# Row maxima of attention scores handled per half of the queries, with scoring 15 steps ahead instead of 24

## The chip, the core and the metric

The kernel runs on one core of one Trainium2 chip. Time is the device time of one execution in microseconds (us). The engines named are PE (TensorE, matrix products and turns), DVE (VectorE), ACT (ScalarE), POOL (GpSimd) and SP (SyncE, which here only issues DMAs and waits).

## What is computed

The reference is one block: a layer norm, 16-head attention with ALiBi bias over 1024 positions for 4 sequences, a mixture of experts (2 of 8) on the same normed input, and a gate.

```python
xn = _layernorm(x)                                   # x: (4, 1024, 128)
q, k, v = split(xn @ Wqkv + bqkv)                    # 16 heads of 8
scores = einsum('bqhd,bkhd->bhqk', q, k) / sqrt(8) - slope[h] * abs(q_pos - k_pos)
probs = softmax(scores, axis=-1)
s = einsum('bhqk,bkhd->bqhd', probs, v) @ Wout + bout
g = silu(moe_ffn(xn) + xn)                           # layer norm, top 2 of 8 experts, 128 -> 512 -> 128
out = x + s * g
```

## The kernel before

The prologue (layer norms, projections, and the split of q and k into three bfloat16 parts in DRAM) ends at about 70 us. Attention then runs in 256 **steps**: 4 batches x 4 groups of 4 heads x 2 halves of the queries x 8 key tiles of 128. Sixteen steps make a group, eight a half of its queries, 64 a batch; step 8 of a group is the first of its second half.

Every score is computed twice. The **transposed scores** (keys on the partitions, `score_pair_t`, L1367 and L1376) are what ACT exponentiates (L849, two instructions of 1024 columns a step) and PE then multiplies by the values (`weigh_values`, L1413). ACT can't subtract a maximum per query there, since the queries lie along the columns, so the negated maximum, split into three bfloat16 parts, is three more rows of the product's operand `qf`. To know it, the **maxima scores** (queries on the partitions, `score_pair`, L1345 and L1354) are computed first, and DVE takes each 512-column bank's maximum (L1096): four banks a step, in a ring of three PSUM banks (`S_RING`). They run `AHEAD_STEPS` = 24 steps ahead of the transposed scores. The first 48 units (a unit is one head by 128 queries, two banks) are scored before step 0, where nothing else runs on the core (`first_scores` L1320, reduced by L1106 over two banks or by L1096). Correspondingly the last 24 steps of the last batch have no maxima scores; there PE does the output projections (L1428, L1430).

A group's maxima take this way, once in 16 steps: DVE joins the halves into `row_max` (`whole_max`, L1111); PE turns that (`spread_max`, L1384, in one bank of the ring, at step 9 of the group before); ACT copies it out twice (L832, L833); POOL makes the three parts (`split_maxima`, L678, L680, L682); SP writes them to `max_dram` (L542), waits for that, and reads them back into `qf` with four DMAs (L547). PE waits for these before the first transposed scores of the group. A turn of the weighed outputs (L1392, read by ACT at L841) takes one more bank of the ring at every eighth step.

SP works strictly in the order written: in each group the loads of the features (L508, L509) and the values (L512) of a later group, as soon as their buffer is free, and then the maxima of the next group (`load_maxima`). After batch 0 it also loads the expert weights (L570, L572). Before the last batch it loads what the experts have written, eight DMAs of 512 KB (L596), and within that batch it loads x again (`load_again`, L553). POOL zeroes the experts' slots within batch 0 (L650, L652), and issues indirect DMAs within batches 1 and 2 (L662, L671). The experts run between step 0 and step 1 of the last batch, from about 657 to 807 us.

Of the kernel before, what the change touches and what calls it, by code (L numbers as in the profile page):

```python
# [154 lines left out]
def gated_attention_moe(nc, x, Wqkv, bqkv, Wout, bout, gate_w, w1, b1, w2, b2, gamma, beta,  # L155
                        query_bias_rows, key_bias_rows, slope_diag, ahead, earlier, identity,
                        places, counting, out):
    with ExitStack() as ctx:
# [10 lines left out]
        max_dram = nc.dram_tensor("max_dram", (2, 3, GH, L), BF16, kind="Internal").ap()  # L169
# [39 lines left out]
        row_max = sb("row_max", [P, GH, KT])  # L209
        neg_max = sb("neg_max", [GH * KT, P])  # L210
        max_parts = sb("max_parts", [GH * KT, 3, P], BF16)
# [121 lines left out]
        BATCH_FILLS = HG * (2 * UNITS + 1 + 2)  # L333
        MOE_AT = B - 1
        MAXIMA_AT = 9
# [4 lines left out]
        def score_bank(k):  # L340
            return S_BANK + k % S_RING
# [51 lines left out]
        PROJECT_AT[STEPS - 4] = ("turn", B - 1, 0)  # L393
        PROJECT_AT[STEPS - 3] = ("multiply", B - 1, 0)
# [83 lines left out]
        def _(sp):  # L478
# [60 lines left out]
            def load_maxima(hg, group):  # L539

                sp.wait_ge(parts_ready, group + 1)
                sp.dma_start(max_dram[hg % 2].rearrange("r h (t q) -> (h t) r q", q=P), max_parts[:]).then_inc(max_out, 16)  # L542
                sp.wait_ge(max_out, 16 * group + 16)
                for half in range(2):
                    row = 64 * half + MAX_ROW
                    for v in (AFTER, BEFORE):
                        sp.dma_start(qf[row:row + 3, hg, :, v],  # L547
                                     max_dram[hg % 2].rearrange("r (s e) q -> e r s q", e=2)[half]).then_inc(max_in[hg], 16)
# [18 lines left out]

            load_maxima(0, 0)
# [40 lines left out]
        def _(pool):  # L609
# [84 lines left out]
            def attention_step(b, n, plan, last=False):  # L694

                at = n % STEPS
                hg, j = divmod(at, GSTEPS)
                if output_at(at - 1, b == 0 and n == 1):
                    normalise(2 * ((b + n // STEPS) * HG + hg) + j // KT - 1)
                if maxima_at(at, last):  # L700
                    split_maxima(b * HG + hg + 1, act_read(b, plan, plan.at[n, "maxima"]))
# [79 lines left out]
        def _(act):  # L781
# [44 lines left out]
            def spread_maxima(b, plan, k, group, bank):  # L826

                act.wait_ge(s_ps, b * BATCH_FILLS + k + 1)
                if not (isinstance(group, int) and group == 0):
                    act.wait_ge(parts_ready, group)  # L830
                    act.wait_ge(max_out, 16 * group)
                nc.scalar.activation(neg_max[:], ps[0:GH * KT, bank, 0:P], ACT.Identity, scale=-1.0)  # L832
                nc.scalar.activation(max_parts[:, 0, :], ps[0:GH * KT, bank, 0:P], ACT.Identity, scale=-1.0).then_inc(e_free, 1)  # L833
# [24 lines left out]
            def attention_step(b, n, plan, last=False):  # L858
# [10 lines left out]
                if (n, "maxima") in plan.at:  # L869
                    spread_maxima(b, plan, plan.at[n, "maxima"], b * HG + hg + 1, score_bank(plan.at[n, "maxima"]))  # L870
# [43 lines left out]
        def _(dve):  # L914
# [193 lines left out]
            def whole_max(hg):  # L1108

                halves = half_max[:, hg % 2].rearrange("p (t h) c -> p h t c", h=GH)  # L1110
                tt(row_max[:], halves[:, :, :, 0], halves[:, :, :, 1], ALU.max).then_inc(max_ready, 1)  # L1111
# [36 lines left out]
            def attention_step(b, n, plan, first=False, last=False, routing=False):  # L1148
# [38 lines left out]
                if row_max_at(at, last):  # L1187
                    dve.wait_ge(e_free, b * BATCH_READS[1] + plan.reads[plan.at[n, "score0"]][1])
                    dve.wait_ge(s_free, dve_read(b, plan, plan.at[n, "score3"]))
                    whole_max(pair[0])  # L1190
# [4 lines left out]
            for n, u in enumerate(first_units):  # L1195
# [3 lines left out]
                if n == UNITS - 1:  # L1199
                    dve.wait_ge(s_free, 2 * UNITS)  # L1200
                    whole_max(0)
# [46 lines left out]
        def _(pe):  # L1248
# [132 lines left out]
            def spread_max(group, bank):  # L1381

                pe.wait_ge(max_ready, group + 1)
                turn(ps[0:GH * KT, bank, 0:P], row_max[:].rearrange("p h t -> p (h t)"), ident[:]).then_inc(s_ps, 1)  # L1384
# [48 lines left out]
            def attention_step(b, n, plan, first=False, last=False, routing=False):  # L1433
# [9 lines left out]
                if more and (at + 1) % GSTEPS == 0:  # L1443
                    pe.wait_ge(max_in[nxt[0]], 16 * 4 * (b + (n + 1) // STEPS + 1))
# [12 lines left out]
                if maxima_at(at, last):  # L1457
                    k = plan.at[n, "maxima"]
                    wait_bank(b, plan, k)
                    spread_max(b * HG + hg + 1, score_bank(k))  # L1460
# [109 lines left out]
```

## Time and profile before

| | us |
|---|---|
| median of 3 runs (lowest, highest) | 979.12 (978.02, 981.88) |
| the profiled execution: its own time | 976.06 |
| the profiled execution: span from first to last instruction | 974.2 |
| first maxima scores, to the first transposed scores | 69.8 to 125.2 |
| a full step of batches 0 to 3, most of them | 2.55 |
| a step without maxima scores or projection, mean | about 2.1 |

The engines' busy shares over the span are PE 91%, DVE 84%, ACT 68% and POOL 34%. These are averages over stages with different limits. The stages are best told apart by the start of `weigh_values`, which occurs once in every step: the distance between two of them is the length of a step.

### The profile page before, as it was taken

What the parts mean: (1) busy time and instruction counts of PE and PEld (TensorE: products, weight loads), DVE (VectorE), ACT (ScalarE), POOL (GpSimd) and SP (SyncE); (2) the same over time, 40 slices, a digit from 0 to 9 for tenths busy, and PEclk for the clock granted to TensorE, in tenths of its full rate; (3) what the DMA queues carried; (4) which work ended last, traced back from release to release, by engine and by line L of the source; (5) the groups of instructions that cost most, each with busy time, mean ns of one, the idle gap of its engine ahead of it and who ended that gap; (6) DMA issues with size and microseconds to landing.
All of it is one profiled execution on the core that took longest, in us unless ns stands there. A gap on an engine that the chain in (4) does not pass through costs nothing.

```text
span 974.2 us, 24194 instructions
## 1 busy us (share of the span) xinstructions
PE 886.2 (91%) x9354; PEld 453.7 (47%) x9355; DVE 818.1 (84%) x1609; ACT 659.1 (68%) x988; POOL 327.7 (34%) x346
## 2 busy tenths in 40 slices
PE   3879699979989999999999999998999999999996
PEld 2664333333424343433424333348999993434343
DVE  7989989988999999999999999996665658999333
ACT  6740057767777777778777777775555558888984
POOL 4760000100000344433367750003444443666300
PEclk9785579999999999999999999999999999999999
DMA  8699610843035440404123040321222218301011
GB/s 201 216 291 326 108 17 4 254 7 60 6 59 172 86 91 29 92 29 82 51 36 55 12 63 5 60 18 59 62 65 65 65 53 204 84 3 47 4 45 44
DMA packets 73379, 78.62 MB, mean 81 GB/s; under 512 B 19825, under 2 KB 52646, under 8 KB 73046
## 3 DMA queue, kind: packets, MB, share of 16 engines
q1 hardware_dynamic: 64472, 59.41, 27.1%
q0 software_dynamic: 8464, 17.58, 6.1%
q8 instruction: 68, 1.11, 0.6%
q14 instruction: 29, 0.24, 0.1%
q10 hardware_dynamic: 346, 0.28, 0.1%
HBM read 44.60 MB, written 32.65 MB: 79 GB/s over the span
## 4 chain that ended last, share of the span: by engine, by line
PE 56%; DVE 35%; issue 5%; DMA 2%; ACT 2%; SPq 0%; POOL 0%; DVEq 0%; ACTq 0%
DVE half_max L1096 26%; PE ps L1413 20%; PE ps L1345 13%; PE ps L1506 7%; PE ps L1515 6%; DVE xn L940 2%; PE ps L1354 2%; PE ps L1392 2%; PE ps L1367 2%; ACT work L849 1%; DVE half_max L1106 1%; DVE stats L926 1%; PE ps L1320 1%; DMA max_dram<-max_parts 1%; PE ps L1499 1%
## 5 line engine op out<-in xcount | busy, mean ns | idle before, releaser
L1096 DVE TENSOR_REDUCE half_max<-ps 128x1 f32<-128x512 f32 x948 | 592.0, 683 | 39.3 <-PE ps L1354 21.3
L849 ACT ACTIVATE work<-ps 128x1024 f32<-128x1024 f32 x512 | 495.9, 1021 | 151.6 <-PE ps L1376 88.9
L1345 PE MATMUL ps<-kf,qf 60*128 60x512 bf16 (+4 forms) x1392 | 258.1, 313 | 33.4 <-DVE half_max L1096 21.3
L1413 PE MATMUL ps<-work,vg 128*32 128x512 f32 x2048 | 274.6, 608 | 0.8 <-ACT work L849 0.8
L1345 PEld LDWEIGHTS ps<-kf,qf 60*128 60x128 bf16 x1392 | 71.0, 93 | 297.3 <-DVE half_max L1096 270.0
L1367 PE MATMUL ps<-qf,kf 63*128 63x512 bf16 (+4 forms) x1536 | 175.1, 307 | 5.2 <-DMA qf<-max_dram 3.3
L691 POOL TENSOR_TENSOR attn<-out_cols,recip 128x128 f32<-128x128 f32 x31 | 12.9, 417 | 395.8 <-DVE recip L1124 395.7
L900 ACT ACTIVATE work<-ps,bias_cols 128x128 f32<-128x128 f32 x284 | 81.2, 368 | 64.2 <-PE ps L1506 64.2
L720 POOL DMA_INDIRECT token_y<-slot_out,slot_homes x71 | 68.3, 962 | 98.9 <-DVE slot_out L1230 96.2
L1376 PE MATMUL ps<-ahead_sb,diag 64*128 64x64 f16 x1536 | 80.5, 190 | 0.0
L1506 PE MATMUL ps<-work 128*128 128x128 f32 x568 | 76.5, 278 | 1.7 <-DVE work L1215 1.7
L1367 PEld LDWEIGHTS ps<-qf,kf 63*128 63x128 bf16 x1536 | 64.7, 95 | 27.2 <-ACT work L849 7.7
L1515 PE MATMUL ps<-w_sb,work 128*128 x568 | 75.1, 275 | 0.5 <-ACT work L900 0.5
L1376 PEld LDWEIGHTS ps<-ahead_sb,diag 64*128 64x128 f16 x1536 | 69.2, 95 | 11.6 <-issue 0.2
L1506 PEld LDWEIGHTS ps<-work 128*128 128x128 f32 x568 | 69.0, 192 | 3.6 <-DVE work L1215 3.0
L1515 PEld LDWEIGHTS ps<-w_sb,work 128*128 128x128 f32 x568 | 69.1, 192 | 0.7 <-issue 0.7
L662 POOL DMA_INDIRECT slot_x<-xn,slot_ids x64 | 62.2, 972 | 18.6 <-issue 18.6
L671 POOL DMA_INDIRECT slot_home<-homes,slot_ids x64 | 61.8, 965 | 18.9 <-issue 18.9
L1354 PE MATMUL ps<-ahead_sb,diag 64*128 64x64 f16 x928 | 63.6, 190 | 0.0
L1413 PEld LDWEIGHTS ps<-work,vg 128*32 128x32 f32 x2048 | 40.5, 108 | 39.2 <-issue 29.4
L1354 PEld LDWEIGHTS ps<-ahead_sb,diag 64*128 64x128 f16 x928 | 52.7, 96 | 11.5 <-issue 0.2
L1228 DVE TENSOR_TENSOR slot_out<-ps,b_bc 128x128 f32<-128x128 f32 x71 | 20.6, 291 | 38.9 <-PE ps L1515 38.8
(158 smaller groups left out, 712.8 us busy)
## 6 DMA issues: line engine op xcount, KB each, us to landing
qf<-q_dram SPq DMA_DIRECT2D x64, 192.0 KB
kf<-k_dram SPq DMA_DIRECT2D x32, 192.0 KB
slot_x<-picked POOLq DMA_DIRECT2D x1, 4608.0 KB, 18.3
slot_in<-slot_x SPq DMA_DIRECT2D x71, 64.0 KB, 1.7
xn<-in_L_attn_x SPq DMA_DIRECT2D x8, 512.0 KB, 5.0
vg<-v_dram SPq DMA_DIRECT2D x16, 236.0 KB, 7.4
v_dram<-work POOLq DMA_DIRECT2D x3, 944.0 KB, 8.6
w_sb<-in_L_ffn_w SPq DMA_DIRECT2D x1, 2048.0 KB, 9.5
```

The source lines that it names most:

```text
L662: nc.gpsimd.indirect_dma_start(slot_x, bass.IndirectOffsetOnAxis(ap=slot_ids[:, c, t:t + 1], axis=0), xn2[:, t * D:(t + 1) * D], None).the ...
L720: nc.gpsimd.indirect_dma_start(token_y, bass.IndirectOffsetOnAxis(ap=slot_homes[:, n, 0:1], axis=0), slot_out[:, n % PLACES], None).then_i ...
L849: nc.scalar.activation(probs[:, at % SLOTS, 2 * pair:2 * pair + 2, :].rearrange("p h q -> p (h q)"), ps[:, 2 * pair:2 * pair + 2, :].rearr ...
L900: last = nc.scalar.activation(hidden[:, i % PLACES, c * P:(c + 1) * P], ps[:, i % 2, c * P:(c + 1) * P], ACT.Gelu, bias=bias_cols[:, bass. ...
L1096: reduce(half_max[:, hg % 2, qt * GH + h, half:half + 1], ps[:, bank, :], AX.X, ALU.max).then_inc(s_free, 1)
L1345: m = mm(bank[:, a - first:z - first], qf[rows, hg, pair, BEFORE if past else AFTER, qt * P:(qt + 1) * P], kf[rows, hg, pair, a:z], start= ...
L1354: m = mm(ps[:, score_bank(k + i), at:at + ROW], diag[rows_of(h, ROW), (hg * GH + h) // 2, 0, u, :], ahead_sb[rows_of(h, ROW), u, :], start ...
L1367: i = mm(ps[:, h, a - first:z - first], kf[rows, hg, pair, kt * P:(kt + 1) * P], qf[rows, hg, pair, AFTER if past else BEFORE, a:z], start ...
L1376: i = mm(ps[:, h, at + u * ROW:at + (u + 1) * ROW], diag[rows_of(h, ROW), (hg * GH + h) // 2, n, u, :], ahead_sb[rows_of(h, ROW), 2 * n + ...
L1413: i = mm(ps[32 * h:32 * h + 32, O_BANK, :], vg[:, hg, col:col + 32], probs[:, at % SLOTS, h, :], start=kt == 0, stop=kt == KT - 1)
L1506: last = mm(ps[:, i % 2, c * P:(c + 1) * P], w1_tile[:, i % 2, c * P:(c + 1) * P], slot_t[:, i % 2, :], start=True, stop=True)
L1515: last = mm(ps[:, 2 + i % 2, 0:D], hidden[:, i % PLACES, c * P:(c + 1) * P], w2_sb[:, bass.ds(e * (CH * D) + c * D, D)], start=c == 0, sto ...
```

## The change

The maxima of a group are handled in two halves of four query tiles each: `row_max` is 128x16 instead of 128x32, the turn gives 16 rows instead of 32, and the write and the four reads carry half the columns each. Each half is turned, split, written and read on its own, so that these come twice in a group. Half number `m` (two per group, counted through all batches) is joined at steps 0 and 8 of a group (it was 7) and turned at steps 2 and 10 (it was 9), for the transposed scores that begin six steps later; PE waits for them at each half instead of at each group. `AHEAD_STEPS` becomes 15 instead of 24: 30 units are scored before step 0 instead of 48, and the last 15 steps are free of maxima scores instead of the last 24. The projections in the free steps begin one step later (49). In the last batch the loads of x are spread over the maxima loads.

```diff
-        AHEAD_STEPS = GSTEPS + 8
+        HALF_UNITS = UNITS // 2
+        AHEAD_STEPS = GSTEPS - 1
         AHEAD_UNITS = 2 * AHEAD_STEPS
-        FIRST_SPREAD = UNITS + 1
+        FIRST_SPREAD = HALF_UNITS + 1
...
-        MAXIMA_AT = 9
+        MAXIMA_AT = 2
...
-            return step % GSTEPS == MAXIMA_AT and not (last and step // GSTEPS == HG - 1)
+            return step % KT == MAXIMA_AT and not (last and step >= FREE_AT + MAXIMA_AT)
...
-            return step % GSTEPS == 2 * GSTEPS - AHEAD_STEPS - 1 and not (last and step // GSTEPS == HG - 1)
+            return step % KT == 0 and not (last and step >= FREE_AT)
...
-                PROJECT_AT[FREE_AT + 8 + 4 * b + c] = ("turn", b, c)
-                PROJECT_AT[FREE_AT + 10 + 4 * b + c] = ("multiply", b, c)
+                PROJECT_AT[FREE_AT + 4 * b + c] = ("turn", b, c)
+                PROJECT_AT[FREE_AT + 2 + 4 * b + c] = ("multiply", b, c)
...
+                    m = 2 * (b * HG + hg) + 1
+                    load_maxima(m)
+                    if last and hg in (1, 2):
+                        load_again(2 * hg - 1)
                     if not (last and hg == HG - 1):
-                        load_maxima((hg + 1) % HG, b * HG + hg + 1)
+                        load_maxima(m + 1)
                     if last and hg < 2:
                         load_again(2 * hg)
-                        load_again(2 * hg + 1)
...
-                if more and (at + 1) % GSTEPS == 0:
-                    pe.wait_ge(max_in[nxt[0]], 16 * 4 * (b + (n + 1) // STEPS + 1))
+                if more and (at + 1) % KT == 0:
+                    pe.wait_ge(max_in[nxt[0]], 16 * 4 * (2 * (b + (n + 1) // STEPS) + nxt[1] + 1))
```

In the order of the instructions this shows at three places. On DVE, from the last copy of the prologue to the reductions of step 0, before:

```order
L1027 COPY attn<-ps 128x256
L1106 TENSOR_REDUCE half_max<-ps 128x2 x32
L1111 TENSOR_TENSOR row_max<-half_max 128x32
L1106 TENSOR_REDUCE half_max<-ps 128x2 x3
L1096 TENSOR_REDUCE half_max<-ps 128x1 x2
L1106 TENSOR_REDUCE half_max<-ps 128x2 x3
L1096 TENSOR_REDUCE half_max<-ps 128x1 x24
```

and on DVE at the same place in the changed program:

```order
L1032 COPY attn<-ps 128x256
L1111 TENSOR_REDUCE half_max<-ps 128x2 x16
L1117 TENSOR_TENSOR row_max<-half_max 128x16
L1111 TENSOR_REDUCE half_max<-ps 128x2 x3
L1101 TENSOR_REDUCE half_max<-ps 128x1 x2
L1111 TENSOR_REDUCE half_max<-ps 128x2 x2
L1101 TENSOR_REDUCE half_max<-ps 128x1 x20
L1117 TENSOR_TENSOR row_max<-half_max 128x16
```

The first join comes after 16 units instead of 32, fewer units follow it, and the next join comes already at step 0.

On SP, from the last loads of what the experts wrote into the last batch, before:

```order
L596 DMA w_sb<-token_y 128x8x128
L508 DMA qf<-q_dram 48x2x1024 x2
L509 DMA kf<-k_dram 48x2x1024
L508 DMA qf<-q_dram 48x2x1024 x2
L509 DMA kf<-k_dram 48x2x1024
L512 DMA vg<-v_dram 128x472
L542 DMA max_dram<-max_parts 32x3x128
L547 DMA qf<-max_dram 3x2x1024 x4
L553 DMA xn<-in_L_attn_x 128x8x128 x2
```

and on SP there in the changed program:

```order
L601 DMA w_sb<-token_y 128x8x128
L509 DMA qf<-q_dram 48x2x1024 x2
L510 DMA kf<-k_dram 48x2x1024
L509 DMA qf<-q_dram 48x2x1024 x2
L510 DMA kf<-k_dram 48x2x1024
L513 DMA vg<-v_dram 128x472
L544 DMA max_dram<-max_parts 16x3x128
L549 DMA qf<-max_dram 3x2x512 x4
L544 DMA max_dram<-max_parts 16x3x128
L549 DMA qf<-max_dram 3x2x512 x4
L555 DMA xn<-in_L_attn_x 128x8x128
```

The place in the row is the same, but what stands there belongs to step 2 of the batch and not to step 9, and a second pair follows.

On SP from batch 0 into batch 1, around the loads of the expert weights, before:

```order
L542 DMA max_dram<-max_parts 32x3x128
L547 DMA qf<-max_dram 3x2x1024 x4
L570 DMA w_sb<-in_L_ffn_w 128x8x512
L572 DMA w_sb<-in_L_ffn_w 128x32x128
L508 DMA qf<-q_dram 48x2x1024 x2
L509 DMA kf<-k_dram 48x2x1024
```

and in the changed program:

```order
L544 DMA max_dram<-max_parts 16x3x128
L549 DMA qf<-max_dram 3x2x512 x4
L575 DMA w_sb<-in_L_ffn_w 128x8x512
L577 DMA w_sb<-in_L_ffn_w 128x32x128
L509 DMA qf<-q_dram 48x2x1024 x2
L510 DMA kf<-k_dram 48x2x1024
L509 DMA qf<-q_dram 48x2x1024 x2
L510 DMA kf<-k_dram 48x2x1024
L513 DMA vg<-v_dram 128x472
L544 DMA max_dram<-max_parts 16x3x128
```

The weights are issued after the maxima of step 58 instead of step 57, and the next maxima on the queue are those of step 2 of batch 1.

## Rows read from the trace of the kernel before

**Rows 1.** The profile page, costliest groups: busy and mean, then idle before and releaser.

```profile
L1345 PEld LDWEIGHTS ps<-kf,qf 60*128 60x128 bf16 x1392 | 71.0, 93 | 297.3 <-DVE half_max L1096 270.0
...
L671 POOL DMA_INDIRECT slot_home<-homes,slot_ids x64 | 61.8, 965 | 18.9 <-issue 18.9
```

**Rows 2.** PE in order of time, batch 2, steps 39 to 43: start us, duration.

```profile
588.67 1.07 PE L1413 MATMUL ps<-work,vg 128*32 128x512 f32 x8
591.29 1.06 PE L1413 MATMUL ps<-work,vg 128*32 128x512 f32 x8
594.42 1.07 PE L1413 MATMUL ps<-work,vg 128*32 128x512 f32 x8
...
595.85 0.28 PE L1384 MATMUL ps<-ident,row_max 128*32 128x128 f32 x1
...
597.57 1.07 PE L1413 MATMUL ps<-work,vg 128*32 128x512 f32 x8
...
600.12 1.07 PE L1413 MATMUL ps<-work,vg 128*32 128x512 f32 x8
```

**Rows 3.** DVE in order of time, first maxima scores: start us, duration.

```profile
71.05 36.28 DVE L1106 TENSOR_REDUCE half_max<-ps 128x2 f32<-128x1024 f32 x32 [1.32 <-PE ps L1320]
107.37 0.22 DVE L1111 TENSOR_TENSOR row_max<-half_max 128x32 f32<-128x32 f32 x1
```

**Rows 4.** PE in order of time, first maxima turned, first transposed scores.

```profile
107.73 0.37 PE L1384 MATMUL ps<-ident,row_max 128*32 128x128 f32 x1 [2.53 <-DVE row_max L1111]
...
125.16 0.81 PE L1367 MATMUL ps<-qf,kf 63*128 63x64 bf16 x4
```

**Rows 5.** SP's DMA issues in order of time, before step 0.

```profile
98.03 0.42 SPq L512 DMA_DIRECT2D vg<-v_dram  x1
109.99 0.30 SPq L542 DMA_DIRECT2D max_dram<-max_parts  x1
111.44 3.46 SPq L547 DMA_DIRECT2D qf<-max_dram  x4
```

**Rows 6.** Windows: length, busy time per engine, then PEclk, DMA share, GB/s.

```profile
104.00:108.50 4.50, 1.89 (x13) 0.78 (x14) 4.46 (x5) 0.36 (x2) 0.00 (x0) 0.50 0.64 112
108.50:110.00 1.50, 1.50 (x18) 0.79 (x14) 0.94 (x2) 0.06 (x1) 1.11 (x3) 0.50 0.00 0
...
327.00:331.00 4.00, 3.87 (x41) 1.16 (x42) 3.93 (x7) 3.15 (x4) 1.94 (x2) 1.00 0.16 54
```

**Rows 7.** SP's DMA issues around the zeroing of the slots, batch 0.

```profile
203.50 0.30 SPq L542 DMA_DIRECT2D max_dram<-max_parts  x1
214.04 2.89 SPq L547 DMA_DIRECT2D qf<-max_dram  x4
```

**Rows 8.** PE in order of time, batch 0, first transposed scores of group 2, then weighing.

```profile
218.53 0.39 PE L1367 MATMUL ps<-qf,kf 63*128 63x64 bf16 x4 [3.26 <-DMA qf<-max_dram]
...
220.24 1.93 PE L1413 MATMUL ps<-work,vg 128*32 128x512 f32 x8
```

**Rows 9.** PE in order of time, batch 1: weighing of step 6.

```profile
329.61 1.07 PE L1413 MATMUL ps<-work,vg 128*32 128x512 f32 x8
```

**Rows 10.** PE in order of time, last batch: weighing of steps 1 and 6.

```profile
807.08 1.07 PE L1413 MATMUL ps<-work,vg 128*32 128x512 f32 x8
...
819.83 1.07 PE L1413 MATMUL ps<-work,vg 128*32 128x512 f32 x8
```

**Rows 11.** SP's DMA issues, last batch: values, maxima written, maxima read.

```profile
824.86 0.43 SPq L512 DMA_DIRECT2D vg<-v_dram  x1
831.66 0.30 SPq L542 DMA_DIRECT2D max_dram<-max_parts  x1
834.66 2.92 SPq L547 DMA_DIRECT2D qf<-max_dram  x4
```

**Rows 12.** PE in order of time, last batch: weighing of steps 40 and 48, free steps.

```profile
909.33 1.07 PE L1413 MATMUL ps<-work,vg 128*32 128x512 f32 x8
...
925.96 1.07 PE L1413 MATMUL ps<-work,vg 128*32 128x512 f32 x8
```

More of the change, by code:

```diff
@@ L390, in gated_attention_moe @@
             for c in range(2):
[L391 to L394 removed]
+                PROJECT_AT[FREE_AT + 4 * b + c] = ("turn", b, c)
+                PROJECT_AT[FREE_AT + 2 + 4 * b + c] = ("multiply", b, c)
+        PROJECT_AT[STEPS - 3] = ("turn", B - 1, 0)
+        PROJECT_AT[STEPS - 2] = ("multiply", B - 1, 0)
         def gate_at(step, last):
@@ L537, in _, with load_maxima @@
             load_values(0, 2)
[L539 to L543, printed above, removed]
+            def load_maxima(m):
+                hg, cols = m // 2 % HG, slice(m % 2 * HALF, (m % 2 + 1) * HALF)
+                sp.wait_ge(parts_ready, m + 1)
+                sp.dma_start(max_dram[hg % 2, m % 2].rearrange("r h (t q) -> (h t) r q", q=P), max_parts[:]).then_inc(max_out, 16)
+                sp.wait_ge(max_out, 16 * m + 16)
                 for half in range(2):
@@ L546, in load_maxima @@
                     for v in (AFTER, BEFORE):
-                        sp.dma_start(qf[row:row + 3, hg, :, v],
-                                     max_dram[hg % 2].rearrange("r (s e) q -> e r s q", e=2)[half]).then_inc(max_in[hg], 16)
+                        sp.dma_start(qf[row:row + 3, hg, :, v, cols],
+                                     max_dram[hg % 2, m % 2].rearrange("r (s e) q -> e r s q", e=2)[half]).then_inc(max_in[hg], 16)
             def load_again(b):
@@ L700, in attention_step @@
                 if maxima_at(at, last):
-                    split_maxima(b * HG + hg + 1, act_read(b, plan, plan.at[n, "maxima"]))
+                    split_maxima((b * STEPS + n) // KT + 1, act_read(b, plan, plan.at[n, "maxima"]))
             split_maxima(0, 1)
@@ L831, in spread_maxima @@
                     act.wait_ge(max_out, 16 * group)
-                nc.scalar.activation(neg_max[:], ps[0:GH * KT, bank, 0:P], ACT.Identity, scale=-1.0)
-                nc.scalar.activation(max_parts[:, 0, :], ps[0:GH * KT, bank, 0:P], ACT.Identity, scale=-1.0).then_inc(e_free, 1)
+                nc.scalar.activation(neg_max[:], ps[0:GH * KT // 2, bank, 0:P], ACT.Identity, scale=-1.0)
+                nc.scalar.activation(max_parts[:, 0, :], ps[0:GH * KT // 2, bank, 0:P], ACT.Identity, scale=-1.0).then_inc(e_free, 1)
             def take_outputs(b, k, nth, half):
@@ L869, in attention_step @@
                 if (n, "maxima") in plan.at:
-                    spread_maxima(b, plan, plan.at[n, "maxima"], b * HG + hg + 1, score_bank(plan.at[n, "maxima"]))
+                    spread_maxima(b, plan, plan.at[n, "maxima"], step // KT + 1, score_bank(plan.at[n, "maxima"]))
                 gate = gate_at(at, last)
@@ L1189, in attention_step @@
                     dve.wait_ge(s_free, dve_read(b, plan, plan.at[n, "score3"]))
-                    whole_max(pair[0])
+                    whole_max((b * STEPS + n) // KT + 1)
             router = choose()
@@ L1383, in spread_max @@
                 pe.wait_ge(max_ready, group + 1)
-                turn(ps[0:GH * KT, bank, 0:P], row_max[:].rearrange("p h t -> p (h t)"), ident[:]).then_inc(s_ps, 1)
+                turn(ps[0:GH * KT // 2, bank, 0:P], row_max[:].rearrange("p h t -> p (h t)"), ident[:]).then_inc(s_ps, 1)
             def turn_output(half, b, plan, k, nth):
@@ L1459, in attention_step @@
                     wait_bank(b, plan, k)
-                    spread_max(b * HG + hg + 1, score_bank(k))
+                    spread_max(step // KT + 1, score_bank(k))
                 for what, seq, c in project_at(at, last):
```

23 lines of the change are left out of this document (12 added, 11 removed).

## The prediction

> **What bounds the kernel now.** I first looked at the page's costliest groups, for who waits for whom. PE's weight loads for the maxima scores sat idle for 297.3 us, 270.0 of them until a reduction on DVE had freed a bank of the ring [rows 1]: in the full steps DVE's reductions and the ring of three banks set the pace. Then I read the step lengths off the starts of the weighing on PE. A plain step takes 600.12 - 597.57 = 2.55 us. A step with a turn of outputs takes 594.42 - 591.29 = 3.13, and one with a turn of maxima 597.57 - 594.42 = 3.15 [rows 2]. So a bank that ACT and not DVE reads costs the ring 0.6 us, about the time of one reduction. The steps free of maxima scores take (925.96 - 909.33) / 8 = 2.08 us, with one turn of outputs and one of maxima among them [rows 12]; there ACT and PE set the pace. Third, the stretch before step 0 is DVE's alone: 32 units in 36.28 us, 1.13 each [rows 3]. Last, I followed each delivery of maxima through PE, SP and PE again, since every one is a wait that can end last.
>
> **A delivery's length.** From the turn to the write's issue it takes 109.99 - 107.73 = 2.26 us [rows 4, 5]; from there to the reads 1.45 with the rings empty [rows 5]; from the first read's issue to the first transposed score 218.53 - 214.04 = 4.49 [rows 7, 8]. Together 8.2 us. The halved transfers have as many DMAs, so I take no gain from their size.
>
> **Its new margin.** The turn stands 1.43 us behind the start of the weighing of its step [rows 2]. It is needed by the transposed scores of the step six later, which start some 1.2 us behind the weighing four steps after the turn's (1.07 of weighing, then a pair of scores). That is 3.15 + 3 x 2.55 + 1.2 - 1.43 = 10.6 us; before it was one plain step more, 13.1. The spare time is 2.4 us instead of 4.9. Where something else stands in the rings or on POOL, it is gone, and now PE, with all behind it, waits at twice as many places.
>
> **The terms, against the profiled execution's 976.06 us.**
>
> *Before step 0.* 18 units fewer: 16 of them before the join at 1.134 and two behind it at about 1.2 (estimate), 20.6 us. The join would be at 71.05 + 16 x 1.134 = 89.2, and the first transposed scores, at 125.16 before, at 104.6. But SP is busy until 98.03 + 0.42 = 98.45 with the features and values of group 2 [rows 5], and the rings still carry them until about 108.5: the DMA share is 0.64 from 104.0 to 108.5, and 0.00 after [rows 4, 6]. The write of the first maxima now goes into these rings at 98.45. If it lands behind what is there, the reads are issued at about 108.7 and PE goes on at 113.2 to 113.6: 8.8 us of waiting. Gain 11.8 us; bounds 20.6 (it passes the others) and 10.
>
> *The bank of the turn.* In full steps there were 14 turns of maxima; now there are 30, one of them in the tail's term below. 15 x 0.60 = +9.0 us. The spread: 0.3 each, if the place two steps behind the turn of outputs suits the ring better, to 0.75; 4.5 to 11.
>
> *The join.* 16 more on DVE. One is 0.22 us long [rows 3]; the step that held it was 591.29 - 588.67 = 2.62 instead of 2.55 [rows 2]. I take 0.12, +1.9; bounds 0 and 3.5. PE's and ACT's smaller turn and copies are in the 0.60; POOL's three operations have idle time around them except in batch 2.
>
> *Zeroing, batch 0.* Here the write of maxima at 203.50 let the reads go only at 214.04, 10.5 us instead of 1.45 [rows 7], behind POOL's zeroing of the slots, whose small packets took that long; PE then idled 3.3 us. The zeroing is written behind POOL's work for step 24, so POOL issues it once it has passed its wait before that: before the normalising after step 16, now the splitting of step 18. That ends 3.13 + 2.55 + 1.43 + 2.26 = 9.4 us behind the weighing of step 16, the normalising about 5 behind it (estimate from the same rows): 4.4 us later. The delivery then ends at 218.53 + 4.4 = 222.9, while PE wants it at 218.53 - 3.26 + 0.7 (more joins and an earlier turn) = 216.0: a wait of 7.0, +3.7. Bounds 0 and 7.
>
> *Batch 1, step 8.* The expert weights are issued behind the maxima of step 58 instead of 57, 3.1 us later. The rings were nearly free at 327 [rows 6], now at 330.1; the write of step 2's maxima, issued at 329.61 - 4 x 2.55 + 1.43 + 2.26 = 323.1 [rows 9], lands then, and the delivery ends at 334.6. PE wants it at 329.61 + 0.6 + 1.2 = 331.4 [rows 9]. +3.2; bounds 0 and 7.
>
> *Batch 2.* An indirect DMA holds POOL for (61.8 + 18.9) / 64 = 1.26 us [rows 1], and 16 fall into eight steps of 21.6 us: 20.2, and with a normalising of 0.4 and a splitting of 1.3 (three operations of 0.4, 0.3 and 0.4 and their waits) 21.9. POOL falls behind, so splittings start up to 2 us late, with packets of these DMAs in the rings. Four deliveries have 2.4 us to spare. +5; bounds 0 and 10.
>
> *Last batch, step 8.* The largest term. SP issues loads until 824.86 + 0.43 = 825.3 [rows 11]: the experts' results, then features and values. The maxima of step 2 stand behind these. The write of step 9, issued at 831.66, let the reads go at 834.66, so the rings were not free until then. The write will be issued at 825.3 and land no earlier, the reads go at 834.7, and PE has the maxima at 834.66 + 4.49 = 839.15. It wants them at 819.83 + 0.6 + 1.2 = 821.6 [rows 10]. +17.5; bounds 9.6 (write and reads pass all others: 825.3 + 5.94 = 831.2) and 19.
>
> *The clock after a wait.* After the 3.3 us of idle time PE ran at half clock: one weighing took 1.93 instead of 1.07 us [rows 2, 8], and a step is then some 1.3 us longer. One such step at the zeroing exists already. I take 0.5 more there, 1 in batch 1 and 2.5 in the last batch: +4; bounds 1 and 9.
>
> *The tail.* Steps 40 to 48 of the last batch become full: 6 plain at 2.55, two with outputs at 3.13, one with maxima at 3.15, 24.7 us for 9 x 2.08 = 18.7. The projections keep their number but have one free step less: 0.5. +6.5; bounds 5 and 8. The loads of x come later within the last batch and POOL's additions with them; PE's wait for ACT's gates behind that would be under 1 us, and I put it at nothing.
>
> Sum: -11.8 + 9.0 + 1.9 + 3.7 + 3.2 + 5.0 + 17.5 + 4.0 + 6.5 = +39.0, thus 1015.1 for a profiled execution. The median of the timed runs was 3.1 above the profiled one, so the forecast is 1018.1; I write 1018.
>
> **A rule weighed against it.** The write at 203.50 waited 10.5 us though it is small and POOL's transfers go through another queue [rows 7]. The Trainium skill, page "DMA: Bandwidth & Descriptors", section "Queues, rings and completion order", says that a DMA engine takes turns between queues packet by packet; by that alone a small write would pass a large one of another queue, and in the zeroing term the bound 0 would hold. The same section says that the semaphore of a DMA only counts once every earlier write of that DMA engine is done, across its queues; by this rule, the trace agrees, the write is held up as measured. For transfers of one queue it says that descriptors start in ring order, which would put the waits before step 0 and in the last batch where the sum has them.
>
> **Rivals.** *The transfers don't queue.* A write of a few KB lands in 1.45 us whatever stands in the rings. For it: the packets of the maxima are small and each DMA engine has few of them. Against it: 10.5 and 3.0 us for the same write at two busy places [rows 7, 11]. Then 20.6 are gained at the start, nothing is lost at the zeroing and in batch 1, 1 in batch 2, and in the last batch 9.6, since SP itself is late, and 1.5 of clock: -20.6 + 9.0 + 1.9 + 1.0 + 11.1 + 6.5 = +8.9, 988.
>
> *Faster.* The ring hides the maxima's bank. A turn at step 9 follows directly on the turn of outputs at step 8; at step 2 or 10 a plain step lies between, and DVE could have caught up so that the bank costs nothing; this with the transfers passing each other, and SP free early. Then -20.6 + 6.5 = -14, 965. It decides once all waits and banks together stay under 14 us; the last batch alone has 9.6 to 17.5 of them, so this is unlikely.
>
> *Deliveries late throughout.* In every group features and values are loaded just before the maxima of step 2. If that load ends 2 us later than the write is issued, each first-half delivery is late, some 12 places at 1 to 2 us and half-clock steps behind them: +15 more, 1033. For it: spare time is only 2.4 us. Against it: the loads start with the group and the write some 9 us behind.
>
> **Chances.** Forecast 0.77, transfers don't queue 0.10, late throughout 0.10, faster 0.03. The forecast's own bounds, not all at one end, give about 1004 to 1030. The range 1000 to 1034 leaves out the 988 case, the faster one, and the ends. About 0.5% (4.9 us) is what a measurement of this kernel can tell from no change: faster by more 0.03, within it 0.02, slower by more 0.95.
>
> **What would show it.** The first transposed scores at about 113.4 with a wait for the maxima's DMA before them, and 104.6 if the first term is wrong. Steps 2 and 10 of a group at 3.15 us. Waits of PE for the maxima's reads: about 9 us at the start, 7 in batch 0, 3 in batch 1, some of 1 to 3 in batch 2, 17 to 18 after the experts, about 40 in all, none in plain groups. PEclk below 1.00 behind the long ones. Free steps only from step 49 on. It is wrong if these waits sum to under 15 us, or if a group of batch 1 that waits for no delivery is longer by over 1.5 us.

## The result

The changed kernel takes 1022.54 us (median of 4 runs, 1018.05 to 1025.62), the kernel before 978.61 beside it: ratio 1.0443, 95% interval [1.0414, 1.0473]. The profiled execution took 1018.05 us, 42.0 more than the 976.06 of before, where the sum of the prediction has 39.0. A "plain" step or group below is one without a wait; all step lengths are distances between the starts of two weighings.

From the profile page after, the two groups that answer to [rows 1], and between them the products of the transposed scores; then their line on the page before, then the view of the waits after for the same wait (us in total, times, longest):

```profile
L1351 PEld LDWEIGHTS ps<-kf,qf 60*128 60x128 bf16 x1446 | 74.9, 94 | 313.5 <-DVE half_max L1101 273.4
L1373 PE MATMUL ps<-qf,kf 63*128 63x512 bf16 (+4 forms) x1536 | 175.7, 310 | 43.1 <-DMA qf<-max_dram 41.2
...
L676 POOL DMA_INDIRECT slot_home<-homes,slot_ids x64 | 62.1, 971 | 18.4 <-issue 18.4
```
```profile
L1367 PE MATMUL ps<-qf,kf 63*128 63x512 bf16 (+4 forms) x1536 | 175.1, 307 | 5.2 <-DMA qf<-max_dram 3.3
```
```profile
PE ps L1373 <- DMA qf<-max_dram: 41.2, 9, 17.4
```

The pace of a full step is still set by DVE and the ring (273.4 us for 270.0). New is the 41.2 us for which PE waited for maxima, at nine places. Before, it waited for them at one place for some length, 3.26 us [rows 8].

PE in order of time, steps 32 to 37 of batch 2 (start, duration), the weighing of each step and the turn of maxima in step 34:

```profile
579.73 1.07 PE L1419 MATMUL ps<-work,vg 128*32 128x512 f32 x8
582.94 1.07 PE L1419 MATMUL ps<-work,vg 128*32 128x512 f32 x8
585.73 1.07 PE L1419 MATMUL ps<-work,vg 128*32 128x512 f32 x8
587.16 0.28 PE L1390 MATMUL ps<-ident,row_max 128*16 128x128 f32 x1
588.88 1.06 PE L1419 MATMUL ps<-work,vg 128*32 128x512 f32 x8
591.43 1.06 PE L1419 MATMUL ps<-work,vg 128*32 128x512 f32 x8
```

The step with the turn takes 588.88 - 585.73 = 3.15 and a plain one 2.55, as before [rows 2]. The step behind the outputs' turn takes 585.73 - 582.94 = 2.79. All 16 steps together take 43.66 us in a group that waits for no delivery, and 42.57 before.

The first delivery. SP's issues (start, duration), and PE at the first transposed scores and the first weighing:

```profile
97.08 0.42 SPq L513 DMA_DIRECT2D vg<-v_dram  x1
97.55 0.43 SPq L544 DMA_DIRECT2D max_dram<-max_parts  x1
107.86 3.48 SPq L549 DMA_DIRECT2D qf<-max_dram  x4
```
```profile
112.78 0.61 PE L1373 MATMUL ps<-qf,kf 63*128 63x64 bf16 x4 [9.48 <-DMA qf<-max_dram]
117.50 1.93 PE L1419 MATMUL ps<-work,vg 128*32 128x512 f32 x8
```

The write was issued 0.05 us behind the values' load and let the reads go 10.3 us later, where it had taken 1.45 with empty rings [rows 5].

The last batch: the last of the experts' results, then the maxima of step 2, then PE, then two windows (length, busy times, PEclk, DMA share, GB/s):

```profile
832.21 2.63 SPq L601 DMA_DIRECT2D w_sb<-token_y  x1
...
839.44 0.43 SPq L513 DMA_DIRECT2D vg<-v_dram  x1
839.92 0.43 SPq L544 DMA_DIRECT2D max_dram<-max_parts  x1
848.40 3.00 SPq L549 DMA_DIRECT2D qf<-max_dram  x4
```
```profile
852.79 1.04 PE L1373 MATMUL ps<-qf,kf 63*128 63x512 bf16 x4 [17.36 <-DMA qf<-max_dram]
854.29 1.93 PE L1419 MATMUL ps<-work,vg 128*32 128x512 f32 x8
857.97 1.06 PE L1419 MATMUL ps<-work,vg 128*32 128x512 f32 x8
```
```profile
837.00:841.00 4.00, 0.00 (x0) 0.00 (x0) 0.00 (x0) 0.00 (x0) 0.00 (x0) 0.52 1.15 235
841.00:857.50 16.50, 4.71 (x27) 1.28 (x27) 1.99 (x4) 3.15 (x5) 0.00 (x0) 0.50 0.35 60
```

All compute engines stood still from 837 to 841 while the rings were full. PE had half the clock (0.50, so 1.2 GHz) to 857.5, so the next step took 857.97 - 854.29 = 3.68 us where 2.55 is plain.

Where the time went, as differences of step lengths between the two profiled executions, beside the prediction's terms:

| | predicted | measured |
|---|---|---|
| start, to the first weighing | -11.8 | -12.4 |
| banks and joins, 14 full groups | +10.9 | +14.0 |
| deliveries of batch 0, with the clock | +4.2 | +4.0 |
| batch 1, with the clock | +4.2 | +2.2 |
| batch 2 | +5.0 | +5.8 |
| last batch, with the clock | +20.0 | +18.8 |
| steps 16 to 31 of the last batch: gate and a join | 0 | +1.1 |
| the experts' stretch | 0 | +1.9 |
| tail | +6.5 | +6.2 |
| outside the profiled span, and rounding | 0 | +0.4 |
| sum | +39.0 | +42.0 |

The experts' stretch, from step 0 of the last batch to the weighing of step 1, takes 151.7 to 154.6 us in the profiled executions of all kernels here, whatever was changed, so its 1.9 belongs to no step of the change. Of the +1.1, 0.6 is step 17, where ACT's gate waited 1.4 us for an addition of POOL's. The other 0.5 is step 25, where the join took 0.70 us instead of 0.19 and ended 0.05 us after an addition of POOL's that ran beside it.

### The profile page after: what moved, and what is told of

Its sections match the earlier page's. It is cut to its first block, busy times and chain, and to the rows that moved or that the text cites. A ratio compares the mean times of both kernels' runs of the same rounds, so it can differ in the third digit from the quotient of the medians.

```text
span 1015.9 us, 24465 instructions
## 1 busy us (share of the span) xinstructions
PE 886.2 (87%) x9370; PEld 453.7 (45%) x9371; DVE 823.1 (81%) x1642; ACT 665.5 (66%) x1020; POOL 345.9 (34%) x394
## 4 chain that ended last, share of the span: by engine, by line
PE 51%; DVE 28%; DMA 10%; SPq 4%; issue 2%; POOL 2%; ACT 2%; DVEq 0%; ACTq 0%; POOLq 0%
DVE half_max L1101 21%; PE ps L1419 17%; PE ps L1351 11%; PE ps L1512 7%; PE ps L1521 6%; DMA max_dram<-max_parts 5%; DMA qf<-max_dram 3%; SPq L549 2%; PE ps L1373 2%; PE ps L1398 2%; PE ps L1360 2%; DVE xn L945 1%; DMA k_dram<-attn 1%; DVE stats L931 1%; ACT work L854 1%
## 5 line engine op out<-in xcount | busy, mean ns | idle before, releaser
L1101 DVE TENSOR_REDUCE half_max<-ps 128x1 f32<-128x512 f32 x982 | 614.6, 683 | 93.6 <-PE ps L1360 54.9
L1351 PE MATMUL ps<-kf,qf 60*128 60x512 bf16 (+4 forms) x1446 | 267.6, 315 | 38.4 <-DVE half_max L1101 34.4
L1351 PEld LDWEIGHTS ps<-kf,qf 60*128 60x128 bf16 x1446 | 74.9, 94 | 313.5 <-DVE half_max L1101 273.4
L1373 PE MATMUL ps<-qf,kf 63*128 63x512 bf16 (+4 forms) x1536 | 175.7, 310 | 43.1 <-DMA qf<-max_dram 41.2
L1382 PE MATMUL ps<-ahead_sb,diag 64*128 64x64 f16 x1536 | 81.8, 190 | 0.0
L1382 PEld LDWEIGHTS ps<-ahead_sb,diag 64*128 64x128 f16 x1536 | 70.9, 95 | 10.2 <-issue 0.4
L667 POOL DMA_INDIRECT slot_x<-xn,slot_ids x64 | 62.7, 980 | 17.4 <-issue 17.4
L1360 PE MATMUL ps<-ahead_sb,diag 64*128 64x64 f16 x964 | 65.8, 190 | 0.0
L1360 PEld LDWEIGHTS ps<-ahead_sb,diag 64*128 64x128 f16 x964 | 55.3, 96 | 12.1 <-issue 0.9
```

What stands on the lines that cost most here:

```text
L667: nc.gpsimd.indirect_dma_start(slot_x, bass.IndirectOffsetOnAxis(ap=slot_ids[:, c, t:t + 1], axis=0), xn2[:, t * D:(t + 1) * D], None).the ...
L1101: reduce(half_max[:, hg % 2, qt * GH + h, half:half + 1], ps[:, bank, :], AX.X, ALU.max).then_inc(s_free, 1)
L1351: m = mm(bank[:, a - first:z - first], qf[rows, hg, pair, BEFORE if past else AFTER, qt * P:(qt + 1) * P], kf[rows, hg, pair, a:z], start= ...
L1360: m = mm(ps[:, score_bank(k + i), at:at + ROW], diag[rows_of(h, ROW), (hg * GH + h) // 2, 0, u, :], ahead_sb[rows_of(h, ROW), u, :], start ...
L1373: i = mm(ps[:, h, a - first:z - first], kf[rows, hg, pair, kt * P:(kt + 1) * P], qf[rows, hg, pair, AFTER if past else BEFORE, a:z], start ...
L1382: i = mm(ps[:, h, at + u * ROW:at + (u + 1) * ROW], diag[rows_of(h, ROW), (hg * GH + h) // 2, n, u, :], ahead_sb[rows_of(h, ROW), 2 * n + ...
```

## Experiments: the order of the transfers

*The last batch.* Theory: the maxima of step 2 only wait because SP has other loads ahead of them. In the changed kernel they go ahead of the results of three batches, the features and the values:

```diff
+                    if last and hg == 0:
+                        load_maxima(2 * b * HG + 1)
+                        for i in range(1, B):
+                            load_tokens(i)
...
```

> The changed kernel, with one edit of SP's order at the start of the last batch: of the experts' results only those of batch 0 are loaded first, then the maxima of step 2 are written and read, and only then come the other results, the features and the values. If the 17.4 us wait of PE at step 7 of the last batch is due to this queue alone, it goes, and the half-clock steps behind it too: 19 us less than the changed kernel, about 1003 us. Rival: the transfers are needed in this order, and the time comes back as a wait for other loads or for POOL's additions: 10 us less or under, 1012 us and more.

Measured: 1003.63 us, ratio 1.0267 [1.0227, 1.0307], 17 us under the changed kernel. (The kernel before took 975.76 us beside this run and 978.61 beside the changed kernel. So "under the changed kernel" is here and below the difference of the two ratios, times about 977 us.) The 17.4 us wait is gone. But the group of steps 16 to 31 now takes 49.12 us instead of 44.80. The view of the waits names what is new there:

```profile
ACT w_sb L886 <- POOL xn L747: 4.6, 2, 4.4
```

ACT's gate waits for an addition of POOL's (L747). POOL comes to it late: its addition of x just before had waited 8.3 us for the load of x, which stands later in this order. So my "at nothing" holds for the gates only while the loads of x are where they were.

*The first delivery.* The first maxima go ahead of bias rows, features and values of group 2:

```diff
...
             load_maxima(0)
+            load_bias_rows(slice(2, 4), rows_in)
+            load_features(0, 2)
+            load_values(0, 2)
             attention(0, False)
```

> The changed kernel, with the first maxima's write and reads put ahead of the loads of bias rows, features and values of groups 2 and 3 in SP's queue before step 0. If the first transposed scores wait for this queue, they start at 104 to 105 us and not at 112.9, and the kernel takes 8 to 9 us less than the changed one, about 1014 us. Rival: the maxima are late for another reason (their own chain of 8 us), or a load that is now behind them is waited for: within 3 us of the changed kernel.

Measured: 1008.52 us, ratio 1.0322 [1.0292, 1.0353], 12 us under the changed kernel. The first weighing is 7.0 us earlier. SP, in order of time:

```profile
92.99 0.32 SPq L540 DMA_DIRECT2D max_dram<-max_parts  x1
94.41 3.05 SPq L545 DMA_DIRECT2D qf<-max_dram  x4
```

The same write lets the reads go after 1.42 us. Of the other 5 us the profiled executions show 1.6 as shorter waits in batch 0; the rest I assign to nothing.

*Both, and the expert weights* moved from the end of batch 0 into batch 1, a step or more away from any maxima:

```diff
+                    if b == 1 and hg == 1:
+                        sp.dma_start(w1_sb[:].rearrange("p (e h) -> p e h", e=E),
+                                     w1.rearrange("e d h -> d e h")).then_inc(weights_in, 16)
...
```

> The changed kernel with three edits of SP's order together: the two of the runs beside it, and the expert weights issued within batch 1 (w1 in group 1, w2 in group 2) instead of ahead of it. Expected: 19 + 8.5 + 2.2 us less than the changed kernel, about 993 us, still 14 us slower than before, since the banks and joins of the 16 extra turns (15 us) and the fuller tail (6 us) outweigh the 20.6 us of the shorter start. Rival, that the late deliveries were all of the loss: 979 us or under.

Measured: 990.75 us, ratio 1.0156 [1.0117, 1.0195]. PE's wait for maxima:

```profile
PE ps L1380 <- DMA qf<-max_dram: 8.1, 7, 2.0
```

So 28 us of the loss of 43 were the place of the small transfers in one queue, and with them mended the change still loses 15. About 5 of these 15 come from the new order itself: the group of steps 16 to 31 of the last batch takes 49.93 us here and 44.80 in the changed kernel, with the same 4.4 us wait of ACT's gate as in e1_last.

## Experiments: the bank, and the margin

*One bank alone.* The kernel before turns its maxima once more, at step 2 of each group, and throws the result away; this runs 15 times:

```diff
+                if again_at(at, last):
+                    k = plan.at[n, "again"]
+                    wait_bank(b, plan, k)
+                    turn(ps[0:GH * KT, score_bank(k), 0:P], row_max[:].rearrange("p h t -> p (h t)"), ident[:]).then_inc(s_ps, 1)
...
```

> The kernel before, with one thing added: at step 2 of each group (15 times) PE turns row_max once more into a bank of the ring and ACT copies it out twice into a tile that nobody reads. No join, no POOL, no DMA. This costs the disputed bank by itself. My step lengths say 0.60 us each, 9.0 us in all, 987.6 us. Rival: two steps behind a turn of outputs the ring has slack and the bank is free: 979 to 981 us.

Measured: 984.42 us, ratio 1.0081 [1.0053, 1.0108], so 7.9 us. PE, batch 2, weighing of steps 33 to 36, with the thrown-away turn in step 34, then steps 41 and 42 around the old turn:

```profile
577.57 1.07 PE L1427 MATMUL ps<-work,vg 128*32 128x512 f32 x8
580.12 1.07 PE L1427 MATMUL ps<-work,vg 128*32 128x512 f32 x8
581.60 0.28 PE L1478 MATMUL ps<-ident,row_max 128*32 128x128 f32 x1
583.27 1.07 PE L1427 MATMUL ps<-work,vg 128*32 128x512 f32 x8
585.82 1.06 PE L1427 MATMUL ps<-work,vg 128*32 128x512 f32 x8
...
599.22 1.06 PE L1427 MATMUL ps<-work,vg 128*32 128x512 f32 x8
600.65 0.28 PE L1398 MATMUL ps<-ident,row_max 128*32 128x128 f32 x1
602.37 1.07 PE L1427 MATMUL ps<-work,vg 128*32 128x512 f32 x8
```

The step of the thrown-away turn takes 583.27 - 580.12 = 3.15, the old one's 602.37 - 599.22 = 3.15, the plain one between 585.82 - 583.27 = 2.55, and a group 43.17 us for 42.57. So the bank costs 0.60 us in full steps two steps behind the outputs' turn as well as right behind it, and the rival by which the ring hides it is out.

*One step more of margin.* The changed kernel with 16 steps ahead, joins at steps 7 and 15, turns at steps 1 and 9:

```diff
-        AHEAD_STEPS = GSTEPS - 1
+        AHEAD_STEPS = GSTEPS
...
-        MAXIMA_AT = 2
+        MAXIMA_AT = 1
...
-            return step % KT == 0 and not (last and step >= FREE_AT)
+            return step % KT == KT - 1 and not (last and step >= FREE_AT)
...
```

> The changed kernel with a lead of 16 steps instead of 15: a half's maxima are complete a step earlier, joined at step 7 (as before the change) and turned at step 1 of the half before, so each delivery has one step (2.55 us) more to spare; SP's order as in the changed kernel. If late deliveries with too little to spare and joins in the step of the outputs' turn are what the trace shows, the short waits of batches 1 and 2 go and steps 7 and 8 fall back: about 12 us less than the changed kernel, 1.031 times before. The two long waits (before step 0, after the experts) belong to SP's queue and stay. Rival: all waits belong to the queue, and the step only lengthens the first stretch: within 4 us of the changed kernel, 1.043.

Measured: 1004.21 us, ratio 1.0297 [1.0263, 1.0331], 14 us under the changed kernel. PE waits 27.6 us for maxima instead of 41.2, at five places instead of nine; the two long ones of the orders stay (5.2 at the start, 17.4 in the last batch). A plain group takes 43.33 instead of 43.66: 0.76 over the kernel before, of which 0.60 is the bank. So the second join, and what moved with it, costs 0.16 with the joins at steps 7 and 15, and 0.49 where the change put them.

*All of it together*: 16 ahead, the orders of all transfers mended, x of batch 0 ahead of the maxima of step 9, and the zeroing in two: the slots at step 2 of batch 0, their homes at step 10.

```diff
...
-                if n == GSTEPS + KT:
+                if n == 2:
                     zero_slots()
+                if n == 10:
+                    set_homes()
...
```

> All repairs in one kernel with halved maxima: lead 16, SP's orders mended (first maxima ahead of the loads, expert weights within batch 1, at the last batch's start only the first of the experts' results ahead of the maxima, and x of batch 0 ahead of the maxima of step 9), the zeroing split into two, behind the maxima of steps 1 and 9 of batch 0. Terms against the kernel before: first stretch -18.1, banks +9, joins +1, fuller tail +5.5, zeroing's wait gone -4, a rest of waits in batch 2 +1: -5.6 us, 0.994 times before. Rival, a handling twice as frequent can't be repaired (other waits take the places of these, as POOL's gates did): 1.005 or more.

Measured: 982.88 us, ratio 1.0068 [1.0042, 1.0094]: my expectation missed. Two waits were left, one of 2.3 us in batch 2 and a long one at step 14 of batch 0, where two steps take 11.83 and 3.53 us instead of 2.73 each. Waits of the window around it, and SP's issues before it:

```profile
PE ps L1390 <- DMA qf<-max_dram: 7.6, 1, 7.6
```
```profile
141.54 0.32 SPq L540 DMA_DIRECT2D max_dram<-max_parts  x1
144.81 3.16 SPq L545 DMA_DIRECT2D qf<-max_dram  x4
```

The write let the reads go after 3.3 us. The reads were issued by 148.0, and PE went on only at 161.7. POOL's transfer of the slots' homes (the place each slot's result goes to, 72 KB) had been in the rings since 141.46.

## Experiments: what holds the rings

The wait that the kernel before has at step 30 of batch 0 [rows 7, 8] asks for the same answer. The kernel before with slots and homes written at step 10 instead of step 24:

```diff
-                if n == GSTEPS + KT:
+                if n == 10:
                     zero_slots()
```

> The kernel before, with POOL's zeroing of the slots issued at step 10 of batch 0 instead of step 24, so that its small packets are done before the maxima of step 25 are written. If the 10.5 us of that write were the zeroing's packets, the wait of 3.3 us and the half-clock step behind it go: 4.2 us less, 0.996 times before. Rival: another delivery or the features of step 16 are late instead: no change.

Measured: 973.96 us, ratio 0.9970 [0.9952, 0.9989]. Step 30 is at 2.55 us, but step 18 takes 5.20, with no wait for maxima. So I had left out a cost. The same with 22 steps ahead instead of 24 and the turn at step 10 instead of 9:

```diff
-        AHEAD_STEPS = GSTEPS + 8
+        AHEAD_STEPS = GSTEPS + 6
...
-        MAXIMA_AT = 9
+        MAXIMA_AT = 10
...
```

> The kernel before, with the early zeroing and a lead of 22 instead of 24 steps (the group's maxima turned at step 10 instead of 9, still once per group). No more turns than before. The first stretch is 4 units shorter (-4.8), the tail has two more full steps (+1), spare time falls from 5 to 2.4 us at 15 deliveries, as in the changed kernel but never at step 2: -4.2 - 3.8 = -8 us, 0.992 times before. Rival: the shorter spare time brings waits as in the changed kernel: no faster than the early zeroing alone.

Measured: 982.19 us, ratio 1.0053 [1.0031, 1.0075], a second miss. The first weighing is 4 us earlier, but step 19 of batch 0 takes 8.66. PE and a window there:

```profile
191.22 0.58 PE L1345 MATMUL ps<-kf,qf 60*128 60x512 bf16 x1 [6.05 <-issue]
191.74 1.93 PE L1413 MATMUL ps<-work,vg 128*32 128x512 f32 x8
```
```profile
186.00:191.00 5.00, 0.00 (x0) 0.00 (x0) 0.61 (x2) 0.79 (x1) 0.00 (x0) 0.78 1.19 83
```

PE waited for nothing that the profile can name, and then everything stood. The trace has one more thing in the rings: blocks of instructions of 16 KB, about one in 8 to 17 us around here. I take them for PE's, which has 18,700 of the trace's 24,200 instructions; the trace doesn't name their engine. None started between 165.0 and 187.4 us. That gives a theory for step 30, the 7.6 us and this stall at once: the homes are 128 x 72 elements of 8 bytes, each to a place of its own, and whatever shares the rings with them waits. The rival is the 4,608 KB of zeros ahead of them in POOL's queue. One line tells them apart, since any order of the homes' places will do:

```diff
-                pool.dma_start(slot_home.rearrange("(n p) c -> p n c", p=P),
-                               homes[:, 4 * T:].rearrange("p (n c) -> p n c", c=2)).then_inc(homes_set, 16)
+                pool.dma_start(slot_home.rearrange("(p n) c -> p (n c)", p=P),
+                               homes[:, 4 * T:]).then_inc(homes_set, 16)
```

I put this line into the kernel before, and into e7_zero, e6_best_halves and e8_lead22_zero.

> The kernel before with one line changed: POOL's write of the slots' first homes (72 KB, 128 x 72 elements of 8 bytes in the trace of before) goes to 128 rows of 576 bytes each in place of 9,216 places of 8 bytes. The slot numbers in it are all different either way and none of them is read as a token's, so the result stays. The zeroing stays at step 24 of batch 0. Theory H (the 8-byte elements hold up the write of the maxima of step 25, issued 203.37 and landed only 213.90): the packets of the homes are gone by about 195, the write lands about 1.5 us after its issue, and the wait at step 30 of batch 0 (6.36 and 3.38 where 2.55 and 2.49 are plain) goes: -4.7 us, ratio 0.995. Rival Z (the 4.7 MB of zeros ahead of it in the same queue hold it up): nothing changes, ratio 1.000, step 30 still 6.4.

Measured: 971.50 us, ratio 0.9944 [0.9922, 0.9966]. The zeros are where they were. The homes' transfer in the kernel before and in this one, from the view of the DMA issues (KB, us to landing):

```profile
slot_home<-homes POOLq DMA_DIRECT2D x1, 72.0 KB, 33.3
```
```profile
slot_home<-homes POOLq DMA_DIRECT2D x1, 72.0 KB, 14.7
```

The 14.7 are spent behind the zeros, which took 15.3 us to land. So as 9,216 elements the homes land 33.3 - 14.7 = 18.6 us later, 2 ns for each; 3.0 of these are the zeros', which took 18.3 in the kernel before. POOL's queue between 193 and 204 us, before and here (packets, MB, share of the 16 DMA engines):

```profile
q0 software_dynamic: 209, 0.23, 86.2%
```
```profile
q0 software_dynamic: 128, 0.40, 9.3%
```

And SP's write of the maxima of step 25 here, issued 10.5 us ahead of the reads in [rows 7]:

```profile
204.32 0.30 SPq L542 DMA_DIRECT2D max_dram<-max_parts  x1
205.78 2.89 SPq L547 DMA_DIRECT2D qf<-max_dram  x4
```

Steps 30 and 31 of batch 0 take 2.55 and 2.49 us where they took 6.36 and 3.38. The Trainium skill, page "DMA: Bandwidth & Descriptors", section "Rules for kernel authors", says that a strided or non-contiguous last dimension becomes one descriptor per element, and to rearrange it so that it is contiguous. Here the last dimension is contiguous, but only two numbers (8 bytes) long, and each pair goes to a place of its own. The same remedy, a longer contiguous run, is worth 18.6 us for 72 KB here.

> e7_zero (the kernel before with zeros and homes written at step 10 of batch 0) with the homes in 128 rows as in e9_rows. Theory H: what e7_zero still lost, 5.20 instead of 2.73 at step 18 of batch 0 (two blocks of PE's instructions took 4.2 us each there, and the homes took 36.7 us from issue to landing), goes as well: -2.5 us against e7_zero, so 971.5 us, ratio 0.994 to 0.995, about as e9_rows. Rival Z: as e7_zero, 0.997.

Measured: 972.20 us, ratio 0.9946 [0.9925, 0.9968]. Step 18 is back at 2.72; it is e9_rows within the interval, so the early place of the zeroing brings nothing once the line is mended.

> e6_best_halves (halves, lead 16, mended orders) with the homes in 128 rows. Theory H: the delivery of step 9 of batch 0, 22.2 us in e6_best_halves, takes 8 to 10, and the wait at step 14 (11.83 and 3.53 in place of 2.73 twice) goes, up to the 15 of a first delivery under load: -8 to -9 us against e6_best_halves, so 974 us, ratio 0.998. The wait at step 22 of batch 2 (about 3.4 us in two steps) stays, as the zeros have nothing to do with it. Rival Z: the zeros' own traffic does it, ratio stays 1.007.

Measured: 975.17 us, ratio 0.9978 [0.9954, 1.0002]. The 11.83 us at step 14 are 2.73 again.

> e8_lead22_zero (before, zeros and homes at step 10, lead 22, turn at step 10) with the homes in 128 rows. In e8_lead22_zero all engines stood still at 188 to 190 us, PE waiting for nothing the profile names, while no block of PE's instructions arrived between 164.9 and 187.3. Theory I (the blocks of instructions queue behind the 8-byte packets): the stall (8.66 and 3.90 at steps 19 and 20 in place of 2.72) and the wait at step 14 (4.65) go: -9 us, so 973 us, ratio 0.996. Rival J (the stall belongs to the place of the scores 22 ahead, not to the packets): it stays, ratio 1.003 to 1.005.

Measured: 976.23 us, ratio 0.9992 [0.9971, 1.0013]. Step 19 is at 2.72. The blocks of PE's instructions that started between 172 and 188 us, in e8_lead22_zero and here (packets, MB, share):

```profile
q8 instruction: 1, 0.02, 0.7%
```
```profile
q8 instruction: 2, 0.03, 1.0%
```

The stall went with the 8-byte elements, and the late block came back. That PE stood because of the block is what the times fit; the trace does not link an instruction to its block, so this part is argued, not shown. Step 14 still takes 4.28 here (4.65 in e8_lead22_zero), a delivery of 13.2 us while the zeros themselves were in the rings. So the rival is out for the long waits, but not for this short one.

What the halves are worth at their best, e11_best_rows against the kernel before, by the same differences: start -19.2, batch 0 -2.1, batch 1 +2.7, batch 2 +6.4, last batch to step 31 +2.4, tail +7.4, outside the span +0.4, together -2.1 before rounding. So nearly all of the 20.6 us that the change can save is saved there, and given back by 0.76 us in each plain group, one late delivery in batch 2 (3.4 us), and the tail. Of the tail, 2.0 us are one join, at step 32 of the last batch. DVE's row of it, and POOL's beside it:

```profile
879.52 2.36 POOL L755 TENSOR_TENSOR xn<-xn 128x1024 f32<-128x1024 f32 x1
879.53 2.39 DVE L1131 TENSOR_TENSOR row_max<-half_max 128x16 f32<-128x16 f32 x1
```

This join of 0.19 us took 2.39 and ended 0.05 us after POOL's addition. So a join can cost far more than its own length where POOL's additions run. No run moves one of the two away, so that it is POOL that holds DVE is argued, not shown. The mended line of the homes alone, in the kernel before, gives 0.9944 for 0.9978. The intervals overlap a little, so the halves at their best are no faster than whole groups, and the kernel before with one line changed is faster than both kernels of this case.

## Why the prediction was right

The sign, the size and most of the places were right: 1018 forecast for 1022.54, inside the range of 1000 to 1034. That the sum comes so near is in part luck: the join, batch 2, the gates and the experts' stretch cost about 7 us more than it has, and the start, batch 1 and the last batch about 4 us less. By its own steps:

- **Start.** -12.4 for the forecast -11.8. The write stood 10.3 us; e2_first, where only the order of the queue is changed, has no wait there. My -11.8 rests on the rings emptying at the time they did before, and they did within 1 us: the reads went at 107.9 where I had 108.7.
- **Bank.** 0.60 was exact in e4_bank, in every group of batch 2.
- **Join: mis-sized.** I took 0.12 for it from the step that held the old join, a plain one. The change puts the joins into the steps with the outputs' turn, and a group that waits for nothing grew by 1.09 (0.8 where it is a batch's first), so 0.49 beside the bank. Over 14 groups banks and joins are +3.1 us against the sum, the main miss. e5_lead16, with the joins at steps 7 and 15, found 0.16. It moved the turns and the lead as well, so that the place of the join alone makes the difference is not shown. My own rows had the plain place only.
- **Zeroing.** The sum was right by luck, +4.0 for 4.2 with the clock, for its places were not. I had all of it at step 30. Steps 22 and 23 took 2.4 us more, for a delivery that I had not counted, and steps 30 and 31 only 1.6 more. That small packets and not the zeros do it is confirmed by e9_rows.
- **Batch 1.** +2.2 for 4.2, a miss of size: step 6 took 4.73 us, 2.2 over plain where I had 3.2, and the clock that I had priced at 1.0 stayed up.
- **Batch 2.** +5.8 for 5.0, at four deliveries. The size was right; that POOL's indirect DMAs make it late was argued and has no run of its own.
- **Last batch.** The wait was 17.4 for 17.5, and with the clock behind it 18.8 for 20.0. e1_last shows that SP's order is the whole of it: there this wait is gone.
- **Gates.** I put them at nothing. They cost 0.6 us here, with 0.5 for the join beside POOL's addition, and the same group costs 5.5 in e1_last.
- **Tail.** +6.2 for 6.5.
- **Waits in all.** 41.2 us for about 40, at nine places.

The rival "transfers don't queue" (988) is out by the start and the last batch. "Late throughout" is out since the groups of batch 1 behind the first wait for no delivery. "Faster" needed the ring to hide the bank, and e4_bank shows that it does not.

## What to carry to other kernels

A small transfer that something waits for costs what stands ahead of it in its queue: before making a delivery smaller or twice as frequent, list what is issued ahead of each one, and put it first. Work that starts earlier by a shorter lead is paid for in each round by the lead's extra turns and joins; price these per round first, here about 1.0 us by 14 against 20.6 once. And where a small wait has no good explanation, look for a transfer whose contiguous runs are short: one such line, 72 KB in runs of 8 bytes, cost this kernel 0.56%.

## What the runs showed of the hardware

- 72 KB written as 9,216 elements of 8 bytes land 18.6 us later than as 128 rows, and hold up to 86.2% of the DMA engines' time (9.3% as rows, in the same 11 us). Other queues' transfers wait with them: a write of maxima took 10.5 us instead of 1.45, and PE went on 13.7 us after the last read's issue.
- Blocks of instructions, 16 KB each, come through the same DMA engines. With the elements above in the rings one came 22 us after the last, and PE stood for 6.05 us with no wait that the profile names; that the one caused the other is argued.
- In the changed kernel PE's waits of 4.5 and 17.4 us were followed by a step at half the clock (granted 0.50), of 3.56 and 3.68 us for 2.55. Of the shorter ones 1.9 and 2.1 us were too (steps of 3.72 and 3.88), while 2.5, 1.6 and 1.2 were not. The 1.95 us wait at step 22 of batch 0 comes again in e1_last and e2_first, and the clock stayed at 1.00 there (2.76): the length alone doesn't decide it.
- A join of DVE's that took 0.19 us elsewhere took 0.70 and 2.39 us where an addition of POOL's ran beside it, and ended 0.05 us after it both times.
